# Where one head's softmax scaling is done: from GpSimd to VectorE, behind the reciprocal

## The chip, the cores and the metric

One core of a Trainium2 chip runs the whole program. The metric is the device time of one execution in microseconds (us), median of several runs. Engines: TensorE does matmuls and transposes, VectorE and ScalarE and GpSimd do the elementwise work, SyncE issues most DMAs. The profile calls them PE (and PEld for PE's weight loads), DVE, ACT, POOL and SP.

## What is computed

```
x = x + attention(layernorm(x))          # x: 4 batches x 512 tokens x 256, all float32
x = x + moe(layernorm(x))                # 8 routed experts, top 2, and 2 shared ones

attention: 16 query heads, 4 key/value heads, head size 128
  q, k = rms_norm(x @ Wq), rms_norm(x @ Wk);  v = x @ Wv
  attn = softmax(causal(q k^T / sqrt(128)))
  out  = (attn v) @ Wo
```

The change lies in the division of the softmax: each row of exponentials is multiplied by one over its sum.

## The kernel before, in words

Every float32 product on TensorE is made of three matmuls, since each operand is held as a high part and a low remainder. ScalarE copies the high part out of the matmul's bank, VectorE subtracts it and writes the low part (`low`, and `pT_lo`, `oT_lo`, `qT_lo` in the names).

The attention runs as 64 steps in a hand-written order. Step s works on 128 query tokens (tile t = s // 4) and one key/value head (g = s % 4) with its GROUP = 4 query heads. A tile sees `keys_of(s)` = 1 to 4 blocks of 128 keys, so that the pattern repeats each 16 steps (one batch). The softmax rows of a step are 128 to 512 columns wide, and lie in `probs`, four heads for each step.

A step's softmax is spread over three steps (LAG = 2):

- in step s, VectorE adds the mask and takes the maxima of the four heads (`row_max`, "rowmax"), and makes the biases of ScalarE's exponential (`exp_bias`, "nbias"), two heads at a time. The matmul of a head's scores can only start when the maximum two heads earlier has been taken, since there are two banks.
- ScalarE takes the exponentials of heads 0 and 1 in step s, those of 2 and 3 at the start of step s + 1. In the middle of step s + 1, VectorE takes the reciprocal of the four row sums (`row_inverse`, "rinv"), and then goes on with sums of squares for the next queries (`sum_squares`, "ssq"), the maxima of heads 2 and 3, the bias, and the low parts of the flipped tiles 2 and 3 if there are so many (`flip_low`). GpSimd waits for the reciprocal and multiplies the four heads' rows in place (`scale_rows`).
- in step s + 2, TensorE transposes the scaled rows (`flip_tile`, "flip"), ScalarE and VectorE write high and low parts (`pT_hi`, `pT_lo`), and TensorE multiplies by the values (`mix`, "mixed").

GpSimd's other work in this phase is small powers for the norms (`rms_scale`, "rq", and `layernorm_scale`, "rstd") and, once a tile, the normalised keys (`normalise_keys`, "kn"). In steps with g = 2 it does the next tile's key norm first: it waits for the `ssq` that VectorE writes right after the reciprocal, and scales the rows after that.

All waits are semaphores written by hand: `s_rinv` for the reciprocal, `s_probs` counts scaled heads. Each engine runs its own instructions in program order.

Of the kernel before, what the change touches and what calls it, by code (L numbers as in the profile page):

```python
# [7 lines left out]
ALU = mybir.AluOpType  # L8
# [6 lines left out]
GROUP = HEADS // KV  # L15
# [4 lines left out]
STEPS = QT * KV  # L20
# [42 lines left out]
def keys_of(s):  # L63

    return s // KV % QT + 1


def flips_before(s):

    return sum(keys_of(v) for v in range(s))  # L70
# [58 lines left out]
def build(nc, x, wq, wk, wv, wo, gq, gk, packed, wr, x2_dram, x2n_dram, slots_dram, out):  # L129

    ctx = ExitStack()
    with ctx:
        def sb(name, shape, dt=F32):
            return ctx.enter_context(nc.sbuf_tensor(name, shape, dt))
# [4 lines left out]
        def sem(name):  # L139
            return ctx.enter_context(nc.semaphore(name))  # L140
# [36 lines left out]
        rowsum, rinv = sb("rowsum", [P, STEPS, GROUP]), sb("rinv", [P, STEPS, GROUP])  # L177
# [11 lines left out]
        def over(first):  # L189
# [12 lines left out]
        h = in_w("h", [P, IT, ROWS])  # L202
# [53 lines left out]
        s_scores, s_max, s_nbias, s_exp, s_rinv, s_probs = (  # L256
            sem("s_scores"), sem("s_max"), sem("s_nbias"), sem("s_exp"), sem("s_rinv"), sem("s_probs"))
        s_flip, s_pT_hi, s_pT = sem("s_flip"), sem("s_pT_hi"), sem("s_pT")
        s_mixed, s_oT_hi, s_oT = sem("s_mixed"), sem("s_oT_hi"), sem("s_oT")
        s_x2n, s_stored = sem("s_x2n"), [sem("s_stored0"), sem("s_stored1")]  # L260

        def probs_of(s, h):

            n_keys = keys_of(s) * P
            return probs[:, (s - 1) % (LAG + 1), h, 0:n_keys] if s else probs_first[:, h, :]
# [48 lines left out]
        def gate_up_weights(pair, which, k, m):  # L314
            _, n = PAIRS[pair]
            c = PAIR_AT[pair] + ((k * 2 + which) * n + m) * P
            return ew_hi[:, c:c + P], ew_lo[:, c:c + P]
# [175 lines left out]
        def _(pool):  # L493
# [44 lines left out]
            def scale_rows(s):  # L538

                pool.wait_ge(s_rinv, s + 1)  # L540
                for h in range(GROUP):
                    row = probs_of(s, h)
                    scale = rinv[:, s % STEPS, h:h + 1].to_broadcast([P, keys_of(s) * P])
                    pool.tensor_tensor(row, row, scale, ALU.mult).then_inc(s_probs, 1)  # L544
# [11 lines left out]
            for s in range(ALL_STEPS):  # L556
                t, g = s // KV, s % KV
                if s and g == 2 and t + 1 < TILES:
                    rms_scale(("K", t + 1, 0))
                    normalise_keys(t + 1)  # L560
                if s:
                    scale_rows(s - 1)
                    for f in middle(s - 1):
                        if f[0] == "Q":
                            rms_scale(f)
                if g == 0 and t >= 2:
                    layernorm_scale(NORM_NO["x2", t - 2])
                if g == 3 and t + 2 < TILES:
                    layernorm_scale(NORM_NO["x", t + 2])
            scale_rows(ALL_STEPS - 1)  # L570
            layernorm_scale(NORM_NO["x2", TILES - 2])
            layernorm_scale(NORM_NO["x2", TILES - 1])
# [324 lines left out]
        def _(dve):  # L897
# [111 lines left out]
            def row_inverse(s):  # L1009

                dve.wait_ge(s_exp, s * GROUP + GROUP)
                nc.vector.reciprocal(rinv[:, s % STEPS, :], rowsum[:, s % STEPS, :]).then_inc(s_rinv, 1)  # L1012

            def flip_low(s, j):
                t = flips_before(s) + j
                dve.wait_ge(s_pT_hi, t + 1)
                low(pT_lo[:, j, :], flip[t % 2][:, :], pT_hi[:, j, :], s_pT)
# [204 lines left out]
            for s in range(ALL_STEPS):  # L1222
# [18 lines left out]
                if s:  # L1241
                    row_inverse(s - 1)
                    for f in middle(s - 1):
                        if f in TOK_NO and f != first:
                            sum_squares(f)
# [22 lines left out]
            dve.sem_inc(s_y, RING2)  # L1268
            last = ALL_STEPS - 1
            row_inverse(last)  # L1270
            for j in range(2):
                flip_low(last - 1, j)
# [202 lines left out]
        def _(pe):  # L1475
# [82 lines left out]
            def flip_tile(s, j):  # L1558
                t = flips_before(s) + j
                if j == 0:  # L1560
                    pe.wait_ge(s_probs, (s + 1) * GROUP)
                if t >= 2:
                    pe.wait_ge(s_pT, t - 1)
                for h in range(GROUP):
                    last = nc.tensor.transpose(flip[t % 2][:, h * P:(h + 1) * P],  # L1565
                                               probs_of(s, h)[:, j * P:(j + 1) * P], ident[:, :])
                last.then_inc(s_flip, 1)
# [75 lines left out]
            for s in range(ALL_STEPS):  # L1643
# [11 lines left out]
                for j in range(min(keys, 2)):  # L1655
                    flip_tile(m, j)
# [8 lines left out]
                for j in range(2, keys):  # L1665
                    flip_tile(m, j)
# [9 lines left out]
            s, z = ALL_STEPS - 2, ALL_STEPS - 1  # L1676
            for j in range(2):
                flip_tile(s, j)
# [167 lines left out]
```

## Time and profile before

| | us |
|---|---|
| median of 3 runs (1046.4 to 1049.65) | 1046.44 |
| the profiled execution | 1046.63 |
| its span, first to last instruction | 1044.8 |
| PE busy in the span | 1004.9 (96%) |
| DVE busy | 750.9 (72%) |
| ACT busy | 662.8 (63%) |
| POOL busy | 400.0 (38%) |

The attention fills about the first 600 us, the experts the rest. The span is what the trace shows, and the profiled execution's own time is 1.8 us longer. In rows of the timeline the columns are the start in us, the duration in us, the engine, the line of the code, the operation, what it writes <- what it reads, and in brackets the idle time of the engine before it with what ended that. The profile has `L544` for the scaling on POOL, `L1012` for the reciprocal, `L988` for the maxima, `L1005` for the biases, `L997` for the sums of squares, `L906` for the low parts, `L930` for the application of a layer norm, `L1565` for the flips.

### The profile page before, as it was taken

What the parts mean: (1) busy time and instruction counts of PE and PEld (TensorE: products, weight loads), DVE (VectorE), ACT (ScalarE), POOL (GpSimd) and SP (SyncE); (2) the same over time, 40 slices, a digit from 0 to 9 for tenths busy, and PEclk for the clock granted to TensorE, in tenths of its full rate; (3) what the DMA queues carried; (4) which work ended last, traced back from release to release, by engine and by line L of the source; (5) the groups of instructions that cost most, each with busy time, mean ns of one, the idle gap of its engine ahead of it and who ended that gap; (6) DMA issues with size and microseconds to landing.
All of it is one profiled execution on the core that took longest, in us unless ns stands there. A gap on an engine that the chain in (4) does not pass through costs nothing.

```text
span 1044.8 us, 19588 instructions
## 1 busy us (share of the span) xinstructions
PE 1004.9 (96%) x6990; PEld 924.7 (89%) x6990; DVE 750.9 (72%) x2115; ACT 662.8 (63%) x1415; POOL 400.0 (38%) x484
## 2 busy tenths in 40 slices
PE   6899999999999999999999999999999999999995
PEld 5788878888879898888898799999999999999985
DVE  5787867787776787677877754438745788778895
ACT  5887667777766776677776743225334666666683
POOL 4555453445464445453555500000370222322232
PEclk9999999999999999999999999999999999999998
DMA  9500000000000000000000216565673232232221
GB/s 294 142 1 16 2 16 16 16 2 16 16 1 16 16 17 1 16 1 16 17 11 11 97 41 217 212 220 210 205 248 78 50 53 42 41 61 42 36 46 21
DMA packets 51376, 67.44 MB, mean 65 GB/s; under 512 B 9168, under 2 KB 47056, under 8 KB 50128
## 3 DMA queue, kind: packets, MB, share of 16 engines
q1 hardware_dynamic: 44128, 56.74, 17.0%
q0 software_dynamic: 7152, 9.46, 5.6%
q8 instruction: 56, 0.92, 0.4%
q14 instruction: 40, 0.33, 0.1%
HBM read 42.79 MB, written 23.40 MB: 63 GB/s over the span
## 4 chain that ended last, share of the span: by engine, by line
PE 71%; issue 10%; DVE 8%; POOL 5%; ACT 5%; DMA 1%; SPq 0%; POOLq 0%; DVEq 0%; ACTq 0%
PE scores L1478 6%; PE scores L1479 5%; PE scores L1480 5%; PE shared L1478 5%; PE shared L1480 5%; PE shared L1479 5%; PE flip L1565 5%; PE summed L1478 4%; PE summed L1479 4%; PE summed L1480 4%; PE mixed L1478 4%; PE mixed L1479 3%; PE mixed L1480 3%; PE flip L1478 3%; PE flip L1480 3%
## 5 line engine op out<-in xcount | busy, mean ns | idle before, releaser
L544 POOL TENSOR_TENSOR probs<-probs,rinv 128x256 f32<-128x256 f32 (+3 forms) x252 | 178.3, 738 | 174.0 <-DVE rinv L1012 174.0
L988 DVE CUSTOM_DVE_ANT_0 probs<-scores,mask 128x256 f32<-128x256 f32 (+3 forms) x252 | 118.9, 488 | 72.1 <-issue 72.1
L677 ACT ACTIVATE probs<-probs,nbias,rq 128x256 f32<-128x256 f32 (+3 forms) x252 | 163.9, 652 | 0.2 <-DVE nbias L1005 0.2
L612 POOL DMA_INDIRECT out<-y,meta x39 | 66.0, 1693 | 187.8 <-DVE y L1304 180.5
L521 POOL TENSOR_TENSOR rq<-ssq,power 128x4 f32<-128x4 f32 x80 | 82.4, 1030 | 94.0 <-DVE ssq L997 94.0
L906 DVE TENSOR_TENSOR pT_lo<-flip,pT_hi 128x512 fp32r<-128x512 f32 x160 | 103.7, 681 | 20.0 <-ACT pT_hi L683 19.9
L906 DVE TENSOR_TENSOR ew_lo<-resident,ew_hi 128x1024 fp32r<-128x1024 f32 (+3 forms) x114 | 112.8, 992 | 1.3 <-ACT ew_hi L691 1.0
L683 ACT ACTIVATE pT_hi<-flip 128x512 fp32r<-128x512 f32 x160 | 88.5, 595 | 22.3 <-PE flip L1565 21.9
L691 ACT ACTIVATE ew_hi<-resident 128x1024 fp32r (+6 forms) x114 | 97.7, 872 | 4.7 <-PE shared L1480 2.6
L1478 PE MATMUL scores<-kT_hi,qT_lo 128*128 128x128 f32 (+3 forms) x256 | 88.0, 344 | 8.0 <-DVE rowmax L988 7.2
L691 ACT ACTIVATE h_hi<-h 128x512 fp32r<-128x512 f32 (+1 forms) x96 | 53.6, 559 | 62.0 <-DVE h L1039 62.0
L1565 PE MATMUL flip<-ident,probs 128*128 128x128 f32 x636 | 86.7, 274 | 5.2 <-POOL probs L544 4.9
L1565 PEld LDWEIGHTS flip<-ident,probs 128*128 128x128 f32 x636 | 72.2, 141 | 12.6 <-POOL probs L544 6.2
L1480 PE MATMUL scores<-kT_hi,qT_hi 128*128 128x128 f32 (+3 forms) x256 | 82.7, 323 | 0.0
L1479 PE MATMUL scores<-kT_lo,qT_hi 128*128 128x128 f32 (+3 forms) x256 | 82.6, 323 | 0.0
L604 POOL DMA_INDIRECT slots_dram<-x_all,slot x32 | 31.2, 976 | 132.7 <-DVEq L1185 123.3
L1478 PE MATMUL shared<-w_hi,xnT_lo 128*128 128x512 f32 x192 | 77.9, 406 | 1.1 <-DVE w_lo L906 1.0
L906 DVE TENSOR_TENSOR h_lo<-h,h_hi 128x512 fp32r<-128x512 f32 (+1 forms) x96 | 57.7, 601 | 29.6 <-ACT h_hi L691 29.1
L1480 PE MATMUL shared<-w_hi,xnT_hi 128*128 128x512 f32 x192 | 76.3, 397 | 0.0
L1479 PE MATMUL shared<-w_lo,xnT_hi 128*128 128x512 f32 x192 | 76.2, 397 | 0.0
L1478 PE MATMUL summed<-wo_hi,oT_lo 128*128 128x256 f32 x256 | 74.7, 292 | 0.5 <-DVE oT_lo L906 0.5
L1478 PE MATMUL scores<-xT_hi,ew_lo 128*128 128x256 f32 x256 | 73.7, 288 | 0.3 <-issue 0.3
(248 smaller groups left out, 3311.1 us busy)
## 6 DMA issues: line engine op xcount, KB each, us to landing
resident<-experts SPq DMA_DIRECT2D x9, 1920.0 KB, 8.2
slots_dram<-rows_out SPq DMA_DIRECT2D x2, 2120.0 KB, 19.5
xb<-x2n_dram SPq DMA_DIRECT2D x16, 256.0 KB
out<-y SPq DMA_DIRECT2D x16, 256.0 KB
xb<-slots_dram SPq DMA_DIRECT2D x16, 256.0 KB
x_tok<-x SPq DMA_DIRECT2D x16, 128.0 KB, 2.2
probs<-Wq SPq DMA_DIRECT2D x8, 256.0 KB, 5.6
x_dram<-rows_out SPq DMA_DIRECT2D x16, 128.0 KB, 1.7
```

Of the source, the lines that this page charges most:

```text
L521: pool.tensor_tensor(rq[:, slot, :], ssq[:, slot, :], power[:, :], ALU.pow).then_inc(s_rms, 1)
L544: pool.tensor_tensor(row, row, scale, ALU.mult).then_inc(s_probs, 1)
L612: pool.indirect_dma_start(out=out, out_offset=bass.IndirectOffsetOnAxis(ap=meta[:, r, EXPERTS:META].bitcast(mybir.dt.int32), axis=0), in_= ...
L677: nc.scalar.activation(row, row, ACT.Exp, bias=nbias[:, u, h:h + 1], scale=rq[:, s % KV, h:h + 1], accum_out=rowsum[:, u, h:h + 1]).then_i ...
L683: nc.scalar.activation(pT_hi[:, j, :], flip[t % 2][:, :], ACT.Copy).then_inc(s_pT_hi, 1)
L691: nc.scalar.activation(out_, src, ACT.Copy).then_inc(s, 1)
L906: nc.vector.tensor_tensor(out_, src, f32(high_), ALU.subtract).then_inc(sem_, 1)
L988: nc.vector.tensor_tensor_reduce(out=probs_of(s, h), in0=scores[p % 2][:, 0:n_keys], in1=mask[:, SEQ - n_keys:SEQ], scale=1.0, scalar=-3.0 ...
L1478: nc.tensor.matmul(out_, a_lo, b_hi, start=first, stop=False)
L1479: nc.tensor.matmul(out_, a_hi, b_lo, start=False, stop=False)
L1480: return nc.tensor.matmul(out_, a_hi, b_hi, start=False, stop=last)
L1565: last = nc.tensor.transpose(flip[t % 2][:, h * P:(h + 1) * P], probs_of(s, h)[:, j * P:(j + 1) * P], ident[:, :])
```

## The change

GpSimd scales three heads of each step. VectorE scales the fourth: right behind the reciprocal it waits for its own `s_rinv`, and multiplies the row by a column of `rinv`. A new semaphore `s_scaled` counts these rows, and TensorE's flip waits for it as well.

```
             def scale_rows(s):
                 pool.wait_ge(s_rinv, s + 1)
-                for h in range(GROUP):
+                for h in range(GROUP - 1):
                     row = probs_of(s, h)
                     scale = rinv[:, s % STEPS, h:h + 1].to_broadcast([P, keys_of(s) * P])
                     pool.tensor_tensor(row, row, scale, ALU.mult).then_inc(s_probs, 1)
...
                 dve.wait_ge(s_exp, s * GROUP + GROUP)
                 nc.vector.reciprocal(rinv[:, s % STEPS, :], rowsum[:, s % STEPS, :]).then_inc(s_rinv, 1)
+                row = probs_of(s, GROUP - 1)
+                dve.wait_ge(s_rinv, s + 1)
+                nc.vector.tensor_scalar(row, row, rinv[:, s % STEPS, GROUP - 1:GROUP], None, ALU.mult).then_inc(s_scaled, 1)
...
                 if j == 0:
-                    pe.wait_ge(s_probs, (s + 1) * GROUP)
+                    pe.wait_ge(s_probs, (s + 1) * (GROUP - 1))
+                    pe.wait_ge(s_scaled, s + 1)
```

The order of instructions on VectorE in step 31 (the last step of the second batch, where the row of step 30 is scaled), before:

```order
761 L1012 RECIPROCAL rinv<-rowsum 128x4
762 L997 TENSOR_REDUCE ssq<-squares 128x4
763 L902 MEMSET junk 1x1
764 L988 ISA probs,rowmax<-scores,mask 128x128
765 L988 ISA rowmax 128x1
766 L902 MEMSET junk 1x1
767 L988 ISA probs,rowmax<-scores,mask 128x128
768 L988 ISA rowmax 128x1
769 L1005 SCALAR_TENSOR_TENSOR nbias<-rowmax,rq 128x2
770 L906 TENSOR_TENSOR pT_lo<-flip,pT_hi 128x512 x2
```

and after:

```order
792 L1013 RECIPROCAL rinv<-rowsum 128x4
793 L1016 TENSOR_SCALAR probs<-probs,rinv 128x512
794 L998 TENSOR_REDUCE ssq<-squares 128x4
795 L903 MEMSET junk 1x1
796 L989 ISA probs,rowmax<-scores,mask 128x128
797 L989 ISA rowmax 128x1
798 L903 MEMSET junk 1x1
799 L989 ISA probs,rowmax<-scores,mask 128x128
800 L989 ISA rowmax 128x1
801 L1006 SCALAR_TENSOR_TENSOR nbias<-rowmax,rq 128x2
802 L907 TENSOR_TENSOR pT_lo<-flip,pT_hi 128x512 x2
```

One instruction has come in between the reciprocal and the sum of squares, and all that follows in the step stands behind it. On GpSimd, in the third tile of the first batch, before (the second of these groups is one with g = 2, where the key norm comes first):

```order
89 L544 TENSOR_TENSOR probs<-probs,rinv 128x384 x4
90 L521 TENSOR_TENSOR rq<-ssq,power 128x4 x2
91 L534 TENSOR_TENSOR kn<-k_tok,rq 128x512
92 L544 TENSOR_TENSOR probs<-probs,rinv 128x384 x4
93 L521 TENSOR_TENSOR rq<-ssq,power 128x4
```

and after:

```order
89 L545 TENSOR_TENSOR probs<-probs,rinv 128x384 x3
90 L522 TENSOR_TENSOR rq<-ssq,power 128x4 x2
91 L535 TENSOR_TENSOR kn<-k_tok,rq 128x512
92 L545 TENSOR_TENSOR probs<-probs,rinv 128x384 x3
93 L522 TENSOR_TENSOR rq<-ssq,power 128x4
```

Each group of four is a group of three, and nothing else has moved.

## Rows read from the trace of the kernel before

**Rows 1.** The page: the span, and busy time of each engine.

```profile
span 1044.8 us, 19588 instructions
PE 1004.9 (96%) x6990; PEld 924.7 (89%) x6990; DVE 750.9 (72%) x2115; ACT 662.8 (63%) x1415; POOL 400.0 (38%) x484
```

**Rows 2.** PE's waits, 20 to 600 us: total us, times, longest.

```profile
PE scores L1478 <- DVE rowmax L988: 7.2, 14, 2.1
PE mixed L1478 <- DVE pT_lo L906: 5.0, 9, 0.7
PE flip L1565 <- POOL probs L544: 4.9, 5, 1.9
```

**Rows 3.** Groups by shape: count, busy us, mean ns, idle before.

```profile
L544 POOL TENSOR_TENSOR probs<-probs,rinv 128x512 f32<-128x512 f32 x64 | 64.6, 1041 | 58.8 <-DVE rinv L1012 58.7
L544 POOL TENSOR_TENSOR probs<-probs,rinv 128x128 f32<-128x128 f32 x60 | 23.2, 417 | 34.2 <-DVE rinv L1012 34.2
L926 DVE TENSOR_SCALAR mv_eps<-mv 128x1 f32<-128x1 f32 x32 | 4.9, 154 | 1.1
L930 DVE TENSOR_SCALAR xn<-x_tok,mv,rstd 128x256 f32<-128x256 f32 x16 | 6.6, 413 | 1.6 <-POOL rstd L513 1.6
```

**Rows 4.** Timeline of steps 22 and 23, POOL and PE.

```profile
214.01 2.33 POOL L544 TENSOR_TENSOR probs<-probs,rinv 128x256 f32<-128x256 f32 x4
216.39 0.87 PE L1565 MATMUL flip<-ident,probs 128*128 128x128 f32 x6 [0.88 <-POOL probs L544]
```

**Rows 5.** Timeline of step 26 (g = 2) behind the reciprocal, POOL, DVE, PEld.

```profile
245.70 1.01 POOL L521 TENSOR_TENSOR rq<-ssq,power 128x4 f32<-128x4 f32 x1 [5.33 <-DVE ssq L997]
247.76 0.68 DVE L906 TENSOR_TENSOR pT_lo<-flip,pT_hi 128x512 fp32r<-128x512 f32 x1
248.50 0.19 PEld L1478 LDWEIGHTS mixed<-pT_hi,v_lo 128*128 128x128 f32 x1 [0.32 <-DVE pT_lo L906]
```

**Rows 6.** Timeline around 205 us, POOL and DVE: a scalar multiplication meets POOL's rows.

```profile
204.74 0.78 DVE L930 TENSOR_SCALAR rows_out<-rows_out,mv,rstd 128x256 f32<-128x256 f32 x1
204.76 0.61 POOL L544 TENSOR_TENSOR probs<-probs,rinv 128x256 f32<-128x256 f32 x1
```

**Rows 7.** Timeline of step 31 from the reciprocal on, POOL and DVE.

```profile
299.04 0.17 DVE L1012 RECIPROCAL rinv<-rowsum 128x4 f32<-128x4 f32 x1
299.29 1.04 POOL L544 TENSOR_TENSOR probs<-probs,rinv 128x512 f32<-128x512 f32 x1 [5.59 <-DVE rinv L1012]
301.06 0.28 DVE L1005 SCALAR_TENSOR_TENSOR nbias<-rowmax,rq 128x2 f32<-128x2 f32 x1
302.39 1.29 DVE L906 TENSOR_TENSOR pT_lo<-flip,pT_hi 128x512 fp32r<-128x512 f32 x2 [1.05 <-ACT pT_hi L683]
```

**Rows 8.** The biases' line: durations in ns, least, median, most.

```profile
L1005 DVE SCALAR_TENSOR_TENSOR nbias<-rowmax,rq x128: 160/161/886, 21.3 to 591.1; 128x2 f32<-128x2 f32 x128
```

**Rows 9.** Timeline of step 2: its third maximum, and the matmul that waits for it.

```profile
36.01 0.08 DVE L988 DVE_READ_ACCUMULATOR2_ANT rowmax<- 128x1 f32 x1
36.21 0.19 PEld L1478 LDWEIGHTS scores<-kT_hi,qT_lo 128*128 128x128 f32 x1 [0.41 <-issue]
```

**Rows 10.** Timeline of steps 61 and 62: a low part, and the load of its product.

```profile
571.56 0.68 DVE L906 TENSOR_TENSOR pT_lo<-flip,pT_hi 128x512 fp32r<-128x512 f32 x1
573.10 0.19 PEld L1478 LDWEIGHTS mixed<-pT_hi,v_lo 128*128 128x128 f32 x1
580.94 1.27 DVE L906 TENSOR_TENSOR pT_lo<-flip,pT_hi 128x512 fp32r<-128x512 f32 x2
581.95 0.19 PEld L1478 LDWEIGHTS mixed<-pT_hi,v_lo 128*128 128x128 f32 x1
```

**Rows 11.** Timeline of step 63 DVE and PEld.

```profile
591.10 0.86 DVE L1005 SCALAR_TENSOR_TENSOR nbias<-rowmax,rq 128x2 f32<-128x2 f32 x1
591.89 1.27 DVE L906 TENSOR_TENSOR pT_lo<-flip,pT_hi 128x512 fp32r<-128x512 f32 x2
592.62 0.19 PEld L1478 LDWEIGHTS mixed<-pT_hi,v_lo 128*128 128x128 f32 x1 [1.14 <-DVE pT_lo L906]
```

More of the change, by code:

```diff
@@ L259, in build @@
         s_mixed, s_oT_hi, s_oT = sem("s_mixed"), sem("s_oT_hi"), sem("s_oT")
+        s_scaled = sem("s_scaled")
         s_x2n, s_stored = sem("s_x2n"), [sem("s_stored0"), sem("s_stored1")]
@@ L540, in scale_rows @@
                 pool.wait_ge(s_rinv, s + 1)
-                for h in range(GROUP):
+                for h in range(GROUP - 1):
                     row = probs_of(s, h)
@@ L1012, in row_inverse @@
                 nc.vector.reciprocal(rinv[:, s % STEPS, :], rowsum[:, s % STEPS, :]).then_inc(s_rinv, 1)
+                row = probs_of(s, GROUP - 1)
+                dve.wait_ge(s_rinv, s + 1)
+                nc.vector.tensor_scalar(row, row, rinv[:, s % STEPS, GROUP - 1:GROUP], None, ALU.mult).then_inc(s_scaled, 1)
             def flip_low(s, j):
@@ L1560, in flip_tile @@
                 if j == 0:
-                    pe.wait_ge(s_probs, (s + 1) * GROUP)
+                    pe.wait_ge(s_probs, (s + 1) * (GROUP - 1))
+                    pe.wait_ge(s_scaled, s + 1)
                 if t >= 2:
```

## Prediction, written before the changed kernel ran

> **What bounds the kernel now.** I read the page first: PE is busy 96% of a span of 1044.8 us, DVE 72%, POOL 38% [rows 1]. So a us counts only where PE would wait for it, and the next view is PE's waits in the attention phase, the only one that the change touches. There PE waits 7.2 us for DVE's maxima, 5.0 us for DVE's low parts and 4.9 us in 5 places for POOL's scaled rows [rows 2]. The last is all that less work on POOL could give back. The others tell that DVE, with less than three quarters busy on the mean, is at some places just in time or late. The timelines show which places: the pattern repeats each 16 steps, so I go through one batch, take for each step what follows the reciprocal on DVE, and look how long it is until PE needs it. I call that the margin.
>
> **What the change removes.** One of four POOL rows in each of 64 steps: 1.04 us each at 512 columns, 0.42 at 128 [rows 3]. Nearly all of it is off the path, since POOL idles before its rows (58.7 us before those of 512 columns alone [rows 3]). It counts at the 5 waits. The common one is in steps with g = 2 and 256 columns: POOL's four rows take 2.33 us, 0.58 from one start to the next (2.33 / 4), and PE's flip has waited 0.88 us for the last [rows 4]. But there POOL starts late because it waits for the sum of squares that DVE writes behind the reciprocal (5.33 us idle [rows 5]), and the new instruction stands in front of that. Its cost there is 0.38 (below). Gain per wait: 0.58 - 0.38 = 0.2 us; five times, **-1.0 us**.
>
> **What the change adds.** 64 scalar multiplications on DVE, with everything later in the step behind them. What does one cost?
>
> *Alone.* Two DVE scalar operations bound it: 0.154 us at one column, 0.413 at 256 columns with two per-row scalars [rows 3]. How fast do columns pass? Such an instruction once starts at 204.74, while a POOL row runs 204.76 to 205.37, and DVE ends at 205.52 [rows 6]: 0.15 us after POOL, for 256 columns. So columns stream at 0.13 us per 256 or a little less, and the rest is fixed. With one per-row scalar in place of two, 256 columns cost between 0.154 + 0.13 = 0.28 and 0.41; I take the middle, 0.35, hence 0.28, 0.35, 0.42 and 0.48 for 128 to 512 columns. The wait for its own reciprocal adds something between 0 and POOL's 0.08 (reciprocal ends 299.21, POOL starts 299.29 [rows 7]); I take 0.03.
>
> *Beside POOL.* Rows 6 show more than the rate: 0.78 us for what takes 0.41 alone. DVE stood still until POOL's row had ended, though that row started 0.02 us after it. The other execution of the same line without POOL beside it is the 0.41. The new instruction meets exactly this: at 50 of 64 reciprocals POOL idles until the reciprocal and starts its first row 0.08 us behind it, and DVE's multiplication starts with it. By the pattern of rows 6 DVE then waits for the whole first POOL row: at 512 columns POOL's row ends 0.08 + 1.04 = 1.12 us behind the reciprocal, and 0.28 more for the columns makes **1.40 us**. At 128 columns: 0.08 + 0.42 + 0.08 = **0.58**. In the other 14 steps (6, 10 and so on to 58, g = 2) POOL is waiting for the sum of squares, so DVE is alone: 0.38, 0.45 and 0.51 at 256 to 512 columns, 0.31 at 128, with the 0.03. Steps 2 and 62 are of the first kind, since POOL has no key norm to wait for behind that reciprocal.
>
> The Trainium skill ("SBUF — State Buffer", section "Who interferes with whom") has this as a lock: DVE in a two-port mode, which a float32 `tensor_scalar` takes, and GpSimd use one pair of ports, and "Whoever issues first gets the shared pair for the whole instruction". That a whole row is waited for, this trace shows (0.78 against 0.41). That the first to issue wins, rows 6 speak against, since POOL's record there starts 0.02 later than DVE's. By the rule DVE, 0.03 behind its reciprocal, would go ahead of POOL's 0.08, which is the first rival below.
>
> **Where that reaches PE.** Each term is delay minus margin.
> - *Steps 10, 26, 42, 58* (g = 2, 384 columns). From the reciprocal to `pT_lo` DVE has no idle time, and PE's load waits 0.32 us for it, starting 0.06 after it ends [rows 5]. Margin 0, delay 0.45: 4 x 0.45 = **1.8**.
> - *Steps 15, 31, 47* (512 columns). Before its `pT_lo` DVE idles 1.05 us for ACT [rows 7], which is the margin. The bias took 0.28 us [rows 7] where its kind takes 0.16 at the median [rows 8], for it too met a POOL row; with one row less and a later start it is clear of it, 0.12 back. 1.40 - 0.12 - 1.05 = 0.23, three times: **0.7**.
> - *Steps 2 and 3* (128 columns). The maximum ends at 36.09, PE's load starts at 36.21 [rows 9]: margin 0.12 against 0.58, and the same again in step 3: 2 x 0.46 = **0.9**.
> - *The end, steps 61, 62, 63* (512 columns, all with POOL). Low part ready 572.24, its load 573.10: margin 0.86. Step 62: first low part ready 581.62 (half a pair of 1.27, by the 0.68 of a single one), load 581.95: margin 0.33 [rows 10]. With the bias' 0.12 back: 0.42 and 0.95. Step 63 has no margin, its load waits 1.14 us for DVE [rows 11]. Its bias took 0.86 us, and so ended at 591.96, with POOL's second row. Now it would start at 591.10 + 1.40 = 592.50, and meet the third row, which ends one row (1.0 from start to start) and the 0.2 for which DVE holds it up after the second did: 593.16. The low part comes as much later, 1.2 us. Sum 0.42 + 0.95 + 1.2 = **2.6**.
> - *Everywhere else* the delay has cover. In steps 0, 1, 4, 5, 8, 9, 13 of each batch, the margins that I read are 1.5 to 5 us; in 6, 7, 11, 12 and 14 they are 0.65 to 1.2 against delays of 0.38 to 1.13, or DVE idles for ACT in between. These are the tightest, and if the cover were gone each us of delay would be one of time: a 0.1 us misjudgement in all of them, over four batches, is 2 us.
>
> Sum: 1.8 + 0.7 + 0.9 + 2.6 - 1.0 = **+5.0 us** on the profiled execution's 1046.63 (which is its span 1044.8 and 1.8 around it), 0.2 above the median of the runs. Forecast: 1051.6 us, 0.5% slower. A measurement of this kernel tells a change from none at about 0.3%, 3.1 us, so this is slightly slower.
>
> **The rivals.**
> - *DVE gets in before POOL at the 50.* Then the delay is 0.31 to 0.51 everywhere. Terms: 1.8 at the g = 2 steps, none at 15, 31, 47 (0.51 under 1.05), 0.4 at the start (twice 0.31 - 0.12), at the end 0 + 0.1 + 0.4, gain 1.0: +1.7, so 1048.3, not distinguishable. For it: DVE's wait can end sooner than POOL's 0.08. Against: rows 6. It decides by some 0.05 us.
> - *Faster: POOL's fourth row was what PE waited for.* All 5 waits shrink by a full row, 0.58 each at 256 columns: -2.9, if the multiplication is hidden on DVE also in the g = 2 steps. It is decided there: the new instruction would have to cost under 0.1 us net on the way to the sum of squares, and the low part of rows 5 would need margin. Time 1043.7. Against: DVE's smallest scalar operation is 0.154 [rows 3].
> - *Slow: the delays do not die out in a step.* 50 x 1.0 + 14 x 0.4 = 56 us more on DVE, on 64 steps; DVE idles 294 us in the whole span [rows 1], and where a step has less to give than it gets, the rest goes on into the next. If those at 0.65 to 1.2 us of margin are all crossed by 0.3, it is 5 x 4 x 0.3 = 6 more: 1057.
>
> **How the numbers follow.** My case 0.52 (1049.5 to 1054 with its unknowns: 0.3 us either way in the seven places that repeat, 0.5 in each of the end's), DVE first 0.28, the faster one 0.10, the slow one 0.10. My case is slower nine times in ten (0.47), the slow one always: slower 0.57. The DVE-first case is within 0.3% nearly always: with the 0.05 of mine and 0.03 of the fast one's edge, same 0.34. Faster 0.09. For the range I take off the fast case's lower half and the slow one's upper: 1045.5 to 1054.5.
>
> **What would show it.** The new line on DVE (L1016, 64 times): at 512 columns near 1.3 us where POOL starts with it, under 0.5 in the g = 2 steps. POOL's row at 512 stays near 1.04 to 1.1. The bias' mean falls slightly from before. PE's wait for POOL's rows falls from 4.9 to about 4, that for `pT_lo` rises from 5.0 by some 5, those for maxima by 0.9. DVE busy rises by 55 to 60 us (by 25 if DVE is first). I am wrong if the new instruction is short everywhere, if margins of 0.65 to 1.2 us are crossed in each batch, or if PE's clock changes.

## The result, and the profile after

| | median us | runs |
|---|---|---|
| before, run beside it | 1046.87 | 4 (1046.4 to 1049.65) |
| after | 1062.31 | 4 (1058.98 to 1063.04) |

The ratio is 1.0136, with a 95% interval of 1.012 to 1.0152: the change costs 15.4 us. The forecast was slower by 5.0 and at most by 8, so it was right in sign and three times too small. The profiled execution took 1062.93 us, its span is 16.3 longer than before.

The page after, span and busy times (as [rows 1]):

```profile
span 1061.1 us, 19590 instructions
PE 1011.6 (95%) x6990; PEld 925.7 (87%) x6990; DVE 795.8 (75%) x2179; ACT 663.7 (63%) x1415; POOL 358.7 (34%) x420
```

DVE has 64 instructions and 45 us more, where 55 to 60 us had been said; POOL has 64 and 41 us less. PE's own busy time is up by 6.7 though it does the same matmuls: some of them ran longer, and that is looked at below. PE's waits after, from 20 to 620 us (engine, what it did, whom it waited for, total us, times, longest), beside [rows 2]:

```profile
PE mixed L1482 <- DVE pT_lo L907: 9.9, 17, 1.9
PE scores L1482 <- DVE rowmax L989: 7.9, 15, 2.1
PE shared L1495 <- DVE v_lo L907: 4.0, 8, 0.8
PE flip L1570 <- POOL probs L545: 3.3, 4, 1.6
```

The first two and the fourth went as predicted in direction. The first two came near in size too; the wait for POOL's rows fell from 4.9 to 3.3, further than to the forecast 4. No step of the prediction speaks of the third: eight times PE wants to transpose the next tile (`shared<-ident,xn`), and the matmul bank is still being read by DVE, which makes the low part of the values out of it (`v_lo`). Before, the same view from 20 to 600 us has one such wait, in step 4, which [rows 2] leaves out:

```profile
PE shared L1491 <- DVE v_lo L906: 0.3, 1, 0.3
```

The groups after, by shape (instruction, count, busy us, mean ns, idle before), beside [rows 3]:

```profile
L1016 DVE TENSOR_SCALAR probs<-probs,rinv 128x512 f32<-128x512 f32 x16 | 19.2, 1202 | 0.6
L1016 DVE TENSOR_SCALAR probs<-probs,rinv 128x384 f32<-128x384 f32 x16 | 14.7, 919 | 0.6
L1016 DVE TENSOR_SCALAR probs<-probs,rinv 128x256 f32<-128x256 f32 x16 | 11.1, 694 | 0.6
L1016 DVE TENSOR_SCALAR probs<-probs,rinv 128x128 f32<-128x128 f32 x15 | 7.2, 479 | 0.5
...
L545 POOL TENSOR_TENSOR probs<-probs,rinv 128x512 f32<-128x512 f32 x48 | 51.0, 1088 | 64.9 <-DVE rinv L1013 64.9
```

A mean mixes two kinds of execution, so here are both at 512 columns, in DVE's timeline (start, duration). The first starts with POOL's first row, the second is in a step with g = 2, where POOL still waits for the sum of squares:

```profile
131.79 1.37 DVE L1016 TENSOR_SCALAR probs<-probs,rinv 128x512 f32<-128x512 f32 x1
...
142.55 0.49 DVE L1016 TENSOR_SCALAR probs<-probs,rinv 128x512 f32<-128x512 f32 x1
```

1.37 and 0.49 us. Each starts 0.035 us behind the reciprocal and ends 1.40 and 0.52 us behind it, where 1.40 and 0.51 had been worked out. Over all widths the row took 0.53, 0.81, 1.09 and 1.37 beside POOL and 0.29, 0.36, 0.42 and 0.49 alone. So the price was right; what went wrong is where it was paid.

**Where the time went.** PE runs the same 6990 matmuls in the same order in both kernels. So I laid the two traces side by side, matmul by matmul, and noted where the second one's lag grows. Its growths add up to 16.2 of the 16.3 us:

| where the lag grows | us | predicted |
|---|---|---|
| start of the program, before any scaled row | 0.65 | 0 |
| steps 2 and 3: maxima, less 0.47 at the flip between | 1.1 | 0.9 |
| `v_lo`: steps 4, 8, 12, 24, 28, 40, 44, 56 (0.49, 0.78, 0.32, 0.97, 0.34, 0.97, 0.34, 0.98) | 5.2 | 0 |
| steps 10, 26, 42, 58: `pT_lo` (0.46, 0.59, 0.57, 0.53) | 2.15 | 1.8 |
| steps 15, 31, 47: `pT_lo` (0.29, 0.21, 0.25) | 0.75 | 0.7 |
| steps 16, 32, 48: `pT_lo` (0.44, 0.45, 0.45) | 1.3 | 0 |
| six places of about 0.2 with no wait that the profile names | 1.3 | 0 |
| the flips of steps 23, 39 and 55, which wait for POOL's rows | -0.8 | -1.0, with the 0.47 above |
| steps 61, 62, 63 (0.31, 0.97, 1.30) | 2.6 | 2.6 |
| matmuls at half clock behind step 63's wait | 1.6 | 0 |
| a DMA of the experts' phase that PE waits for | 0.4 | 0 |

The flip of step 7 gave back 0.3 too, and two growths of 0.14 around it, with no wait that the profile names, take that away again. Each line that the prediction named came within 0.4 us of its size. The other 10.4 us are in lines that it set at zero.

**The values' low part.** Before, DVE from the reciprocal of step 23 over that of step 24 to the low part of the values, and PE's transpose that needs the bank:

```profile
219.94 0.16 DVE L1012 RECIPROCAL rinv<-rowsum 128x4 f32<-128x4 f32 x1
...
226.87 0.17 DVE L1012 RECIPROCAL rinv<-rowsum 128x4 f32<-128x4 f32 x1
...
228.81 0.68 DVE L906 TENSOR_TENSOR v_lo<-shared,v_hi 128x512 fp32r<-128x512 f32 x1
...
229.82 0.38 PE L1491 MATMUL shared<-ident,xn 128*128 128x128 f32 x2
```

The low part ends at 229.49, PE starts at 229.82 with no bracket, so it had not waited. When it does wait, it starts 0.06 us behind the low part's end (after: 235.47 and 235.53), so the margin was 0.33 - 0.06 = 0.27 us. The same stretch after:

```profile
224.67 0.17 DVE L1013 RECIPROCAL rinv<-rowsum 128x4 f32<-128x4 f32 x1
...
232.10 0.17 DVE L1013 RECIPROCAL rinv<-rowsum 128x4 f32<-128x4 f32 x1
232.30 0.81 DVE L1016 TENSOR_SCALAR probs<-probs,rinv 128x256 f32<-128x256 f32 x1
233.03 0.68 DVE L998 TENSOR_REDUCE ssq<-squares 128x4 f32<-128x516 f32 x1
...
234.79 0.68 DVE L907 TENSOR_TENSOR v_lo<-shared,v_hi 128x512 fp32r<-128x512 f32 x1
...
235.53 0.44 PE L1495 MATMUL shared<-ident,xn 128*128 128x128 f32 x2 [0.66 <-DVE v_lo L907]
```

Subtract the starts. The reciprocal of step 23 is 4.73 us later than before (PE's lag there is 4.7 too), that of step 24 5.23, the low part 5.98. So step 23's row left 0.50 of its delay for step 24, for DVE has no idle time between them, and step 24's own row added 0.75: 1.25 us less the margin of 0.27 is 0.98, against the 0.97 in the table (of which 0.66 stand as a wait). The steps 12, 28, 40, 44 and 56 had margins of 0.28 to 0.33 us before. The steps 4 and 8 had none: PE started 0.06 us behind the low part's end, in step 4 after a wait of 0.34. The growth comes in the step in which DVE makes the values' low part, once a tile, and this is why all eight are divisible by four.

**The bias at one key block.** Step 16 before (DVE, then PEld). The low part's first half ends at 164.02 (163.34 + 0.68), its load starts 1.48 us later; I had read a margin of 1.47 us for a delay of 1.40:

```profile
163.27 0.16 DVE L1005 SCALAR_TENSOR_TENSOR nbias<-rowmax,rq 128x2 f32<-128x2 f32 x1
163.34 1.28 DVE L906 TENSOR_TENSOR pT_lo<-flip,pT_hi 128x512 fp32r<-128x512 f32 x2
...
165.50 0.19 PEld L1478 LDWEIGHTS mixed<-pT_hi,v_lo 128*128 128x128 f32 x1
```

After, with POOL:

```profile
166.29 1.37 DVE L1016 TENSOR_SCALAR probs<-probs,rinv 128x512 f32<-128x512 f32 x1
...
168.73 0.84 DVE L1006 SCALAR_TENSOR_TENSOR nbias<-rowmax,rq 128x2 f32<-128x2 f32 x1
169.50 1.27 DVE L907 TENSOR_TENSOR pT_lo<-flip,pT_hi 128x512 fp32r<-128x512 f32 x2
...
166.34 3.22 POOL L545 TENSOR_TENSOR probs<-probs,rinv 128x512 f32<-128x512 f32 x3 [4.18 <-DVE rinv L1013]
...
170.23 0.19 PEld L1482 LDWEIGHTS mixed<-pT_hi,v_lo 128*128 128x128 f32 x1 [0.73 <-DVE pT_lo L907]
```

The bias of two columns took 0.84 instead of 0.16 us. It started at 168.73 in POOL's third row and ended with it (166.34 + 3.22 = 169.56). Before, the same instruction slipped through without a loss. So the low part is 1.40 + 0.68 = 2.08 us late instead of 1.40. Of the 0.6 us beyond the margin PE loses 0.44, since before the load ran 0.2 us ahead of its matmul (165.50 and 165.72). The maxima are short here (0.28 us, since this step's own scores have one key block while the rows that are scaled have four), so the bias comes early and still meets a row.

**The clock.** Step 63's wait for its low part grew from 0.71 to 1.89 us on PE, and what came behind it is seen in PE's timeline after:

```profile
606.85 0.50 PE L1482 MATMUL mixed<-pT_hi,v_lo 128*128 128x512 f32 x1 [1.89 <-DVE pT_lo L907]
...
607.73 0.63 PE L1482 MATMUL mixed<-pT_hi,v_lo 128*128 128x512 f32 x1
608.15 0.63 PE L1483 MATMUL mixed<-pT_lo,v_hi 128*128 128x512 f32 x1
```

The matmuls of 512 columns take 0.63 instead of 0.39 us. The windows after give the granted clock (the column behind the x-counts, before the DMA share):

```profile
604.00:607.00 3.00, 1.11 (x6) 0.59 (x5) 2.97 (x10) 1.82 (x5) 2.17 (x2) 1.00 0.00 0
607.00:611.00 4.00, 4.00 (x16) 3.43 (x17) 2.54 (x5) 1.58 (x6) 2.78 (x3) 0.57 0.01 4
611.00:615.00 4.00, 4.00 (x29) 3.66 (x29) 3.19 (x6) 3.14 (x6) 0.44 (x1) 1.00 0.00 0
```

0.57 on the mean of 607 to 611, of which 3.4 of the 4 us are at the lower level, 1.2 GHz, and 1.00 again from 611. PE had been busy 1.11 of the 3 us ahead. Eleven matmuls at that clock cost 1.6 us. Before, the same place read 1.00 throughout.

### The profile page after: what moved, and what is told of

Its sections match the earlier page's. It is cut to its first block, busy times and chain, and to the rows that moved or that the text cites. A ratio compares the mean times of both kernels' runs of the same rounds, so it can differ in the third digit from the quotient of the medians.

```text
span 1061.1 us, 19590 instructions
## 1 busy us (share of the span) xinstructions
PE 1011.6 (95%) x6990; PEld 925.7 (87%) x6990; DVE 795.8 (75%) x2179; ACT 663.7 (63%) x1415; POOL 358.7 (34%) x420
## 4 chain that ended last, share of the span: by engine, by line
PE 53%; DVE 21%; issue 15%; ACT 6%; POOL 4%; DMA 2%; SPq 0%; POOLq 0%; DVEq 0%; ACTq 0%
DVE pT_lo L907 5%; PE scores L1482 4%; PE scores L1484 4%; PE scores L1483 4%; PE shared L1482 4%; PE shared L1484 4%; PE shared L1483 4%; DVE probs L1016 3%; PE summed L1482 3%; PE summed L1484 3%; PE summed L1483 3%; PE mixed L1482 3%; PE flip L1482 3%; PE flip L1484 3%; PE flip L1483 3%
## 5 line engine op out<-in xcount | busy, mean ns | idle before, releaser
L545 POOL TENSOR_TENSOR probs<-probs,rinv 128x256 f32<-128x256 f32 (+3 forms) x189 | 137.1, 752 | 186.7 <-DVE rinv L1013 186.7
L689 ACT ACTIVATE oT_hi<-mixed 128x512 fp32r<-128x512 f32 x64 | 38.1, 596 | 61.3 <-PE mixed L1484 61.2
L1482 PE MATMUL mixed<-pT_hi,v_lo 128*128 128x512 f32 x160 | 66.8, 417 | 10.1 <-DVE pT_lo L907 9.9
```

What stands on the lines that cost most here:

```text
L1482: nc.tensor.matmul(out_, a_lo, b_hi, start=first, stop=False)
```

## The experiments

Each ratio is against runs of the kernel before made beside the experiment: 1048.04 us (median of 11) for the runs with POOL behind DVE's row, with the form that also sums, without g = 3, and with the row later in the step; 1047.78 us (median of 14) for the other four. The changed kernel was not run again beside them, so it is compared by its ratio, 1.0136. All edits are to the changed kernel.

### POOL starts only behind DVE's row

```
             def scale_rows(s):
-                pool.wait_ge(s_rinv, s + 1)
+                pool.wait_ge(s_scaled, s + 1)
```

> GpSimd waits for VectorE's scaled row (s_scaled) instead of the reciprocal, so the two never start together; all else as in the changed kernel. Theory 1 (the cost is VectorE standing still for GpSimd's first row, and this delay passing the margins of its readers): VectorE's multiplication falls to 0.29, 0.36, 0.42, 0.49 us at 128 to 512 columns, the delay to 0.3 to 0.5 us; what is left are the steps 10, 26, 42, 58 (2.1 us), little at v_lo, the start and the end (1.5 us together), less 0.9 of gain at GpSimd: 1049 to 1050. Theory 2 (one more instruction in this place costs, however short): 1058 or more. Theory 3 (GpSimd starting later is felt): PE's wait for scaled rows rises over the 4.9 us of before.

Measured 1052.92 us (1051.01 to 1054.22), ratio 1.0047 [1.003, 1.0064]. The new line, and PE's waits for it:

```profile
L1016 DVE TENSOR_SCALAR probs<-probs,rinv 128x512 f32<-128x512 f32 x16 | 7.8, 486 | 0.6
...
PE mixed L1482 <- DVE pT_lo L907: 7.2, 13, 1.2
...
PE shared L1495 <- DVE v_lo L907: 1.7, 5, 0.6
```

486 ns at every one of the 16, and the span falls from 1061.1 to 1050.9: about ten of the sixteen us were the standing still for POOL's first row and what followed from it. POOL's later start was not felt: PE's wait for its rows stayed at 3.3 us. Neither form leaves the kernel as fast as before: even at 0.49 the row is in the way of `v_lo` and of the g = 2 steps. I had expected 1049 to 1050 and missed by 3, again by counting those two too low.

### POOL nudged by 0.04 us

```
                 pool.wait_ge(s_rinv, s + 1)
+                pool.memset(spare[:, s:s + 1], 0.0)
                 for h in range(GROUP - 1):
```

`spare` is a new tile that nothing reads.

> As the changed kernel, but GpSimd writes four bytes in each partition of a spare tile (a memset of one column, some 0.1 us) before its first row of each step. Theory 1 (whoever claims the ports first has them, and GpSimd now wins by less than 0.1 us although its record starts 0.04 us later): now VectorE gets in first in all 64 steps, takes 0.29 to 0.49 us, and GpSimd's first row is stretched instead, by up to 0.3 us; time as with GpSimd waiting for VectorE's row, 1052 to 1053. Rival (GpSimd is served first whatever the order): 0.53 to 1.47 us on VectorE, and 1062 to 1064.

Measured 1052.96 us (1052.57 to 1053.57), ratio 1.0051 [1.0033, 1.0068], as expected. Nothing is waited for that wasn't before, and POOL has more to do. Step 16 in this kernel, DVE and POOL:

```profile
163.56 0.49 DVE L1018 TENSOR_SCALAR probs<-probs,rinv 128x512 f32<-128x512 f32 x1
...
165.12 0.84 DVE L1008 SCALAR_TENSOR_TENSOR nbias<-rowmax,rq 128x2 f32<-128x2 f32 x1
...
163.58 0.10 POOL L543 MEMSET spare<- 128x1 f32 x1 [4.15 <-DVE rinv L1015]
163.64 3.30 POOL L547 TENSOR_TENSOR probs<-probs,rinv 128x512 f32<-128x512 f32 x3
```

In the changed kernel POOL's row starts 0.043 us behind DVE's and DVE stands still for 0.9 us; here it starts 0.082 behind, DVE runs its 0.49 through, and POOL's rows take 3.30 instead of 3.22. 0.04 us decide which of the two waits, and with it 9 us of the kernel. The nudge also puts an instruction of POOL's own where its wait stood, but the late placing below shows the same without one: there POOL's row starts three times 0.020 us behind DVE's, straight behind its own key norm, and DVE stands still (0.78 us for 256 columns instead of 0.36); four times it starts 0.205 us behind, and DVE goes first (0.46 for 384 columns instead of 0.42). No run here has a distance between 0.045 and 0.081 us. The bias still meets POOL's second row (0.84), which is the same contention at the next place.

### The multiplication in a form that also sums

```
-nc.vector.tensor_scalar(row, row, rinv[...], None, ALU.mult)
+nc.vector.tensor_scalar(row, row, rinv[...], 0.0, ALU.mult, ALU.add, accum_out=spare[...])
```

> The same multiplication on VectorE, in the same place, in a form that also writes a sum (accum_out, adding 0.0), which by the skill's page does not use the second pair of ports. Theory 1 (the two engines lock each other out of a shared pair of ports): it doesn't wait for GpSimd's row, and takes its columns at one a cycle, about 0.35, 0.48, 0.61, 0.75 us and the read of the sum, in spite of twice the cycles shorter than 0.53, 0.81, 1.09, 1.37: 1051 to 1053. Rival (it is memory traffic or the order of issue that holds it, not the form): 1.4 us and more at 512 columns, and 1062 or more.

Measured 1054.75 us (1053.57 to 1055.58), ratio 1.0065 [1.0048, 1.0082], 1.75 us above the expected range, of which about 1.2 is that the kernel before ran slower beside it (1048.04 against 1046.87).

```profile
L1017 DVE TENSOR_SCALAR_CACHE_REDUCE probs<-probs,rinv 128x512 f32<-128x512 f32 x16 | 11.9, 747 | 0.6
L1017 DVE TENSOR_SCALAR_CACHE_REDUCE probs<-probs,rinv 128x128 f32<-128x128 f32 x15 | 5.2, 347 | 0.5
...
L546 POOL TENSOR_TENSOR probs<-probs,rinv 128x512 f32<-128x512 f32 x48 | 48.6, 1041 | 63.7 <-DVE rinv L1014 63.7
```

POOL's record starts just as close to it as in the changed kernel, and neither waits: 747 ns everywhere, 1041 on POOL as in [rows 3]. By its columns it is the slower instruction ((747 - 347) / 384 = 1.04 ns for a column, against (487 - 288) / 384 = 0.52), and the kernel is some 7 us faster with it (1.0065 against 1.0136). By the Trainium skill ("SBUF — State Buffer", section "Who interferes with whom") a `tensor_scalar` can take the shared ports, "not the form that also writes out its accumulator"; the trace agrees.

### No row on DVE in steps that scale for g = 3

```
+def on_dve(s):
+    return s % KV != 3
```

(and POOL scales `GROUP - on_dve(s)` heads; these rows were scaled in the steps 4, 8, 12, 16 and so on.)

> The rows of the steps with g = 3, which are scaled in steps with g = 0, stay all four with GpSimd; the other 48 steps as changed. Theory: the terms that the prediction missed lie in the steps with g = 0: the low part of the values (v_lo), for which TensorE's turn of the next tile waits (4.8 us in all), and steps 16, 32, 48 (1.7 us), where the bias meets GpSimd's third row. They go, and what is left of the 15.4 us is 8 to 9: 1055. Rival: the loss is spread over all steps, and a quarter of them gives a quarter, 4 us: 1058.5.

Measured 1054.8 us (1054.37 to 1056.2), ratio 1.0065 [1.0048, 1.0081], as expected. PE's waits:

```profile
PE mixed L1493 <- DVE pT_lo L917: 9.1, 14, 1.9
...
PE shared L1506 <- DVE v_lo L917: 0.3, 1, 0.3
```

The wait for `v_lo` falls from 4.0 in 8 to 0.3 in 1, and the 1.9 of step 63 stays with its slow matmuls behind it (0.57 again as the clock of 600 to 604). A quarter of the rows carried about half of the loss, among them the whole of what I had set at zero for DVE.

### No row on DVE in the last four steps

```
+def on_dve(s):
+    return s < ALL_STEPS - 4
```

> The rows of the last four steps (60 to 63) stay all four with GpSimd, the other 60 as changed. Theory: the steps 61, 62 and 63 cost 2.6 us by waits for low parts, and the last of these waits, 1.9 us, is followed by 11 matmuls at half the clock (another 1.6 us). Both go: 4.2 below the 1062.3 of the changed kernel, 1058, with no matmul at half clock near 600 us. Rival: the clock falls there for another reason (it is not the wait), and only 2.6 go: 1059.7, with the slow matmuls still there.

Measured 1058.46 us (1057.82 to 1059.29), ratio 1.0101 [1.0083, 1.0119], as expected: 0.35% below the ratio of the change, 3.7 us for 4 of 64 rows. Its windows around step 63's wait:

```profile
598.00:601.00 3.00, 3.00 (x28) 2.91 (x27) 1.60 (x5) 1.88 (x4) 0.14 (x1) 1.00 0.00 0
601.00:605.00 4.00, 3.30 (x17) 2.37 (x16) 3.58 (x10) 3.57 (x8) 3.95 (x5) 1.00 0.01 2
```

The wait is 0.7 us again, the clock 1.00, and the 2.6 us of the end went together with the 1.6 at half clock.

### The same row, later in the step

The multiplication leaves its place behind the reciprocal and goes behind the step's last low part of the flipped tiles. It still comes a whole step before PE's flip needs it.

```
 (row_inverse: reciprocal only)
                 for j in range(2, keys):
                     flip_low(m, j)
+                if s:
+                    scale_last(s - 1)
                 for f in late(s):
```

> VectorE's multiplication is moved from behind the reciprocal to behind the low parts of the flipped tiles, the last work of a step that TensorE waits for soon. Theory 1: no reader of the step is delayed, VectorE idles there in most steps, and GpSimd's key norm no longer stands behind it, so that its row saved is a whole one at the waits of steps 7, 23, 39, 55 (0.58 each): 1044 to 1046, a little faster than before. Rival: the multiplication meets GpSimd's later rows, and its delay goes into the next step's maxima, or TensorE's flip now waits for it: 1049 or more.

Measured 1045.13 us (1043.9 to 1046.29, 8 runs), ratio 0.997 [0.996, 0.9981], as expected: with the same 64 instructions it beats the kernel before. PE's waits, and step 16 on DVE:

```profile
PE scores L1487 <- DVE rowmax L989: 6.8, 13, 2.1
PE mixed L1487 <- DVE pT_lo L907: 5.1, 9, 0.7
PE flip L1575 <- POOL probs L545: 2.5, 4, 1.4
...
162.98 1.28 DVE L907 TENSOR_TENSOR pT_lo<-flip,pT_hi 128x512 fp32r<-128x512 f32 x2
164.18 1.08 DVE L1018 TENSOR_SCALAR probs<-probs,rinv 128x512 f32<-128x512 f32 x1
```

PE's waits for DVE are back near [rows 2] (5.0 and 7.2), that for POOL is halved from its 4.9. The instruction still meets a POOL row (1.08 us), but there nobody waits for what stands behind it. The rival "faster" was right that POOL's fourth row is worth something.

### More rows to DVE in the late place

Two of four heads in each step:

> The late placing, with two heads' rows on VectorE and two on GpSimd. If TensorE's waits for GpSimd's rows (0.36 us four times and 1.4 once in the late version) are all that is left to gain, they go, another 2.5 us: 1042.5. Rival: VectorE has no more idle time to give at some steps, its second multiplication reaches the next step's maxima or TensorE's flips: 1046 or more.

Measured 1044.96 us (1043.37 to 1046.01, 10 runs), ratio 0.9975 [0.9966, 0.9985]. POOL's wait is down to 1.0, but PE's flip now waits 1.0 us once for `pT_lo`, which hadn't been there.

Two heads only for the rows that POOL scales behind the key norm (`s % KV == 1`), none on DVE else:

> The late placing, but only for the rows of steps with g = 1 (scaled in steps with g = 2, where GpSimd does the key norm first), two heads there, none elsewhere. Theory: only these rows are ever waited for, so that this has all the gain of two heads in every step, 1042.5, and none of its risk. Rival: two multiplications in a step with g = 2 delay the low parts or the next maxima: 1045 or more.

Measured 1044.09 us (1043.07 to 1044.49, 6 runs), ratio 0.9963 [0.995, 0.9976]: the lowest of all, with 32 rows on DVE instead of 64 or 128. Both were expected at 1042.5 and came 1.6 to 2.5 above it. The intervals of the three late ones overlap, so I don't claim an order among them, only that each is faster than the kernel before.

## Why the prediction was wrong

- *The mechanism: right.* DVE stands still for POOL's first row at the 50 reciprocals and not at the 14 of g = 2, by rows 6. Durations came within 0.05 us. The rule of the Trainium skill ("SBUF — State Buffer", section "Who interferes with whom") that whoever issues first gets the ports can't be read off the starts of the records: DVE's comes first by 0.043 and it loses, by 0.082 and it wins. The rival built on it did not happen, and the nudge showed what it would have given: 5.2 us over the kernel before beside it, not 1.7, since the rival left out some of the same places.
- *The step that failed: "Everywhere else the delay has cover".* There I read for each step when PE needed the maxima and `pT_lo`, the two that [rows 2] names. But whoever stands behind the insertion is late, not only those whose readers wait already. Of the eight places of `v_lo`, step 4 stood in the wait view with 0.3 us, and I passed over it; step 8 had no margin and the other six 0.27 to 0.33 us, less than DVE was late, and a wait view can't show a margin. That is 5.2 us; the run without those steps' row shows that it is this row's, for there the wait is back at its 0.3 us of before. The second omission is in the delay: I took one step's for each place, and where DVE has no idle time the step before adds its own.
- *"With one row less and a later start it is clear of it": right where it was said, wrong at one key block.* In steps 15, 31 and 47, of which I had said it, it held: the bias is back at 0.16 us, and the 0.7 forecast came as 0.75. But the bias moves later in every step, POOL's row boundaries move too, and in steps 16, 32 and 48 the two met where they hadn't: 0.84 for 0.16, and 1.3 us in all. I had put this margin (1.47 against 1.40) among those that cost nothing. The mean of all biases fell from 260 to 224 ns, as forecast, and hides the three.
- *Step 63: right in size, and then the clock.* 1.2 predicted, 1.3 measured. That its 1.9 us wait would be followed by 1.6 us of matmuls at half clock, I had only as a last remark ("if PE's clock changes"), at no price. The run without the last four steps' rows shows that it goes with the wait.
- *The rest.* 0.65 at the start lies before the first scaled row and 0.4 at a DMA in the experts. I count neither to the change. The first comes and goes between kernels that don't differ up to there (see below), the second was there in three experiments (0.6 to 0.8 us) and not in the others. Six growths of about 0.2 us have no wait of their own, and their cause stays open.
- *The rivals.* "Slow" was nearest, and stood at one in ten. It says that a step's delay goes on into the next where DVE has no idle time, and steps 23 and 24 show just that (0.50 us handed on). It gave 6 us for 20 margins, five in each batch. It was 6.5 us, at `v_lo` in eight places and at the bias in three, mostly in steps that neither I nor this rival had counted as tight, so that the sizes agree is in part luck.

The sum as it should have been: 5.0 as forecast, 5.2 and 1.3 for the two crossed margins, 1.6 for the clock are 13.1; the three small lines bring it to 15.5 (1.3, 0.65, 0.4), and the terms named came 0.8 us above their forecast together.

## What to carry to other kernels

Before an instruction is put into an engine's stream, list every instruction behind it up to the next idle time, with the reader of each, those that wait for a bank to come free too, and take the margin of each: the view of waits lists only those that are crossed already, and a short row in it is a margin of zero. Put work that nobody needs soon behind the last product that somebody awaits; here the same 64 multiplications cost 15 us in one place and gave back 3 in another. And don't let a VectorE `tensor_scalar` and a GpSimd row be released by the same event: here VectorE stood still for a whole row. Letting GpSimd wait for VectorE's row, delaying it by 0.04 us, or the form that also sums each took back 7 to 9 us.

## What the runs showed of the hardware that I had not expected

- The winner between DVE and POOL is decided within 0.04 us: a memset of one column on POOL (0.10 us) ahead of its rows turned DVE's mean at 512 columns from 1202 to 487 ns and took 9 us off the kernel (1.0051 against 1.0136).
- A wait of 1.89 us on PE was followed by eleven matmuls at 1.2 GHz, in the changed kernel and in the one without rows for g = 3. In the kernel before a wait of 1.92 us was not. Here are PE's row, and the window behind it with its clock of 1.00:

```profile
68.98 1.09 PE L1565 MATMUL flip<-ident,probs 128*128 128x128 f32 x8 [1.92 <-POOL probs L544]
...
69.00:73.00 4.00, 4.00 (x31) 3.83 (x32) 2.76 (x7) 1.66 (x4) 0.90 (x1) 1.00 0.02 6
```

  So the length of the wait alone doesn't decide it. What else does, these runs don't tell.
- At the start of the program PE's matmuls run from 3.0 us on as at half clock (in the kernel before 0.63 us for 512 columns from 8 to 10 us, where the clock column still reads 1.00); that stretch ended at 6.3 to 7.1 us in six of the profiled executions and at 11 to 12.5 in the four others, though the kernels don't differ up to there. Where it ended early, a wait behind it (`w_lo`) was longer: between the two kernels 1.60 us were gained and 1.50 of them lost again at 11.9 us. A second stretch at half clock, still before any scaled row, ran from 21.2 to 24.6 us before and from 20.5 to 27.3 after; these two, a wait for the normalised keys at 15 us that is 0.37 longer, and 0.7 regained at the next wait for maxima make the 0.65 of the table. Why the stretches differ stays open.
